# A third half tile in flight in the feed beside causal attention

### What is the reference?

```python
qkv = lora_linear(_layernorm(x), w_attn, b_attn, la_attn, lb_attn)       # 16 heads of 16 channels
att = softmax(where(causal, q @ k.T / 4, -inf)) @ v
x = x + _layernorm(lora_linear(att, w_proj, b_proj, la_proj, lb_proj))
h = _layernorm(x)
for blk in range(3):
    y = _qlora_linear(h, qweights[2 * blk], ...)                          # int4 weights, 256 x 256
    y = _layernorm(y, ln_gamma[blk], ln_beta[blk])
    y = gelu(y)
    y = _qlora_linear(y, qweights[2 * blk + 1], ...)
    h = y + h
x = x + _layernorm(h)
```

### Which lines change?

The buffers zT, hT, u and y of the ordinary tiles become lists of half-tile lanes: two in feed_mem, and a third in qkv_mem, which held the weights of the projections at the start and grows from 1792 to 2048 columns. Half number 2t + k works in lane (2t + k) mod 3, so it follows the half three before it. Small tiles for the norms get six rows in place of four, and each lane has its own semaphores. In the list, the first piece of a projection depends on the result of the half three before; it depended on the last matmul step (not the result) of the same half of the tile before. The quarters of the last tile keep two lanes' buffers, with two semaphore sets of their own. The reads of x still use two slots. The durations and dues of the list are unchanged.

```diff
@@ plan and its helpers
+LANES = 3
+def half_before(t, k, n):
+    j = 2 * t + k - n
+    return (j // 2, j % 2) if j >= 0 else None
+def lane(t, k):
+    return (0, LANES, 1, LANES + 1)[k] if t == NT - 1 else (2 * t + k) % LANES
...
-            found = [(ENDING, t - 1, k, pieces(ENDING, t - 1) - 1)] if 0 < t < NT - 1 else [("evac_fold", FOLDS - 1, 0)] if not t else []
+            prior = half_before(t, k, LANES) if t < NT - 1 else None
+            found = [] if t == NT - 1 else [("result",) + prior] if prior else [("evac_fold", FOLDS - 1, 0)]
...
-            chain = ("result", t - 1, h) if t else None
+            prior = (t - 1, h) if t == NT - 1 else half_before(t, k, LANES)
+            chain = ("result",) + prior if prior else None
...
-                if name == ("sc_att" if t == NT - 1 else "add_x") and t:
-                    found.append(("store", t - 1, h))
+                if name == ("sc_att" if t == NT - 1 else "add_x") and prior:
+                    found.append(("store",) + prior)
@@ attend_and_feed
-        zT, hT = (g["feed_mem"][:, n * NC * TT:(n + 1) * NC * TT].rearrange("p (c t) -> p c t", c=NC) for n in range(2))
-        u, y = (g["feed_mem"][:, n * NB * C:(n + 1) * NB * C].rearrange("p (b c) -> p b c", c=C) for n in range(2, 4))
+        EACH = NC * HT
+        flat = [[g["feed_mem"][:, (2 * n + s) * EACH:(2 * n + s + 1) * EACH] for s in range(2)] + [g["qkv_mem"][:, n * EACH:(n + 1) * EACH]] for n in range(4)]
+        zT, hT = ([m.rearrange("p (c t) -> p c t", c=NC) for m in flat[n]] for n in range(2))
+        u, y = ([m.rearrange("p (b c) -> p b c", c=C) for m in flat[n]] for n in range(2, 4))
...
-        st, mv, tmp = sb("stC", [P, NB, 6]), sb("mvC", [P, NB, 2]), sb("tmpC", [P, 4, NB])
-        rstd, nmr = sb("rstdC", [P, NB]), sb("nmrC", [P, NB])
+        LANE_ROWS = LANES * NB // 2
+        st, mv, tmp = sb("stC", [P, LANE_ROWS, 6]), sb("mvC", [P, LANE_ROWS, 2]), sb("tmpC", [P, 4, LANE_ROWS])
+        rstd, nmr = sb("rstdC", [P, LANE_ROWS]), sb("nmrC", [P, LANE_ROWS])
...
+        def place_in(t, k):
+            return (lane(t, k), 0, NB // 2) if t < NT - 1 else (k // 2, k % 2, 1)
+        def own(buf, t, k):
+            s, b, n = place_in(t, k)
+            return buf[s][:, b:b + n, :]
...
+        def stored_before(eng, t, k):
+            s, _, _ = place_in(t, k)
+            many = sum(lane(*x) == s for x in halves if (x[0] < NT - 1 if t == NT - 1 else x < (t, k)))
+            if many:
+                eng.wait_ge(stored[s], 16 * many)
...
-                        if t:
-                            h = 2 * k // parted(t)
-                            dve.wait_ge(stored[h], 16 * t)
-                        link(k, scaled(t, k, u))
-                        nc.vector.tensor_tensor(xt[:, b, :], xt[:, b, :], y[:, b, :], ALU.add).then_inc(dve_ok[k], 1)
+                        stored_before(dve, t, k)
+                        link(s, scaled(t, k, own(u, t, k)))
+                        nc.vector.tensor_tensor(xt, xt, own(y, t, k), ALU.add).then_inc(dve_ok[s], 1)
@@ build
-        g = dict(ident=sb("ident", [P, P]), qkv_mem=sb("qkv_mem", [P, (NC + NF) * P]), feed_mem=sb("feed_mem", [P, LA_AT + 2 * NB * C]), wpT=sb("wpT", [P, NC, C]),
+        g = dict(ident=sb("ident", [P, P]), qkv_mem=sb("qkv_mem", [P, 4 * NC * HT]), feed_mem=sb("feed_mem", [P, LA_AT + 2 * NB * C]), wpT=sb("wpT", [P, NC, C]),
```

More of the change, by code:

```diff
@@ L196, in weight_buffers @@
              w_late=late[:, 0:(NC + NF) * C].rearrange("p (o i) -> p o i", i=C),
-             la=late[:, LA_AT:].rearrange("p (k i) -> p k i", i=C), lbT_late=g["qkv_mem"],
+             la=late[:, LA_AT:].rearrange("p (k i) -> p k i", i=C), lbT_late=g["qkv_mem"][:, 0:(NC + NF) * P],
              lb=sb("lb_nat", [P, NO, R]), scl=sb("scl", [P, NF, C // GROUP]), cols=sb("cols_nat", [COLS, P]))
@@ L1150, in attend_and_feed @@
         f_ok, dve_ok, act_ok, pool_ok, dve_chain, pool_chain, stored = (
-            [sem(f"{n}{k}") for k in range(4)] for n in ("f_ok", "dve_ok", "act_ok", "pool_ok", "dve_chainC", "pool_chainC", "stored"))
+            [sem(f"{n}{k}") for k in range(LANES + 2)] for n in ("f_ok", "dve_ok", "act_ok", "pool_ok", "dve_chainC", "pool_chainC", "stored"))
         x_halves = d["x"][0].rearrange("(t k b p) c -> t k p b c", k=2, b=NB // 2, p=P)
         out_blocks = d["out"][0].rearrange("(t b p) c -> t p b c", b=NB, p=P)
+        halves = [(t, k) for t in range(NT - 1) for k in range(2)]
         def rows(t, k):
@@ L1163, in toks, with own_t, slots @@
             return slice(k * n, (k + 1) * n)
+        def place_in(t, k):
[3 more added lines that the diff above has]
+            return buf[s][:, b:b + n, :]
+        def own_t(buf, t, k):
+            s, b, n = place_in(t, k)
+            return buf[s][:, :, b * P:(b + n) * P]
+        def slots(t, k):
+            s, b, n = place_in(t, k)
+            return slice(s * (NB // 2) + b, s * (NB // 2) + b + n)
         def bank(name, t, k):
@@ L1187, in inputs_done @@
                 if a in STEPS:
[L1188 removed]
+                    eng.wait_ge(f_ok[lane(t, k)], done[a, t, k])
                 elif a == "x_load":
@@ L1205, in normed @@
         def normed(name, t, k):
-            return in_rows(name, t, k) if t == NT - 1 else u[:, rows(t, k), :]
+            return in_rows(name, t, k) if t == NT - 1 else own(u, t, k)
         with nc.Block() as block:
@@ L1244, in _, with link @@
                         part_done(sp, "result", t, k)
-                        sp.dma_start(out_blocks[t][:, rows(t, k), :], y[:, rows(t, k), :]).then_inc(stored[k], 16)
-                for k in range(4):
-                    sp.wait_ge(stored[k], 16 * (NT if k < 2 else 1))
+                        sp.dma_start(out_blocks[t][:, rows(t, k), :], own(y, t, k)).then_inc(stored[lane(t, k)], 16)
+                for s in range(LANES + 2):
+                    sp.wait_ge(stored[s], 16 * sum(lane(t, k) == s for t in range(NT) for k in range(parted(t))))
             @block.gpsimd
             def _(pool):
[L1251 to L1257, removed]
+                links = [0] * (LANES + 2)
+                def link(s, ins):
+                    links[s] += 1
+                    ins.then_inc(pool_chain[s], 1)
+                    pool.wait_ge(pool_chain[s], links[s])
                 def root(t, k):
-                    b = rows(t, k)
+                    b, s = slots(t, k), lane(t, k)
                     r, w, v = rstd[:, b], tmp[:, 0, b], tmp[:, 1, b]
@@ L1298, in _ @@
                         if name.startswith("rs"):
-                            root(t, k).then_inc(pool_ok[k], 1)
+                            root(t, k).then_inc(pool_ok[lane(t, k)], 1)
                         elif name.startswith("sq"):
-                            nc.gpsimd.tensor_tensor(u[:, rows(t, k), :], zT[:, :, toks(t, k)], zT[:, :, toks(t, k)], ALU.mult).then_inc(pool_ok[k], 1)
-                        else:
-                            mine, xt = y[:, rows(t, k), :], xC[:, t % 2, rows(t, k), :]
-                            nc.gpsimd.tensor_tensor(xt if name == "add_x" else mine, mine, xt, ALU.add).then_inc(pool_ok[k], 1)
+                            z = own_t(zT, t, k)
+                            nc.gpsimd.tensor_tensor(own_t(uT, t, k), z, z, ALU.mult).then_inc(pool_ok[lane(t, k)], 1)
+                        else:
+                            mine, xt = own(y, t, k), xC[:, t % 2, rows(t, k), :]
+                            nc.gpsimd.tensor_tensor(xt if name == "add_x" else mine, mine, xt, ALU.add).then_inc(pool_ok[lane(t, k)], 1)
             @block.scalar
@@ L1323, in _ @@
                             part_done(act, f"pc{m}", t, k)
-                            last = nc.scalar.activation(y[:, rows(t, k), :], y[:, rows(t, k), :], ACT.Tanh)
+                            last = nc.scalar.activation(own(y, t, k), own(y, t, k), ACT.Tanh)
                         else:
-                            act.wait_ge(f_ok[k], done[f"turn{m}", t, k])
+                            act.wait_ge(f_ok[lane(t, k)], done[f"turn{m}", t, k])
                             for c in range(NC):
                                 col = m * NC + c
-                                last = nc.scalar.activation(zT[:, c, toks(t, k)], in_channels(name, t, k)[:, c, :], ACT.Gelu,
+                                last = nc.scalar.activation(own_t(zT, t, k)[:, c, :], in_channels(name, t, k)[:, c, :], ACT.Gelu,
                                                             bias=g["beta"][:, col:col + 1], scale=g["gamma"][:, col:col + 1])
@@ L1334, in _ @@
                         if name == "sc_att":
-                            act.wait_ge(stored[2 * k // parted(t)], 16 * t)
+                            stored_before(act, t, k)
                         src = xC[:, t % 2, rows(t, k), :] if name == "norm_x" else normed(name, t, k)
-                        for j, b in enumerate(range(NB)[rows(t, k)]):
```

(69 more changed lines are left out.)

96 lines of the change are left out of this document (48 added, 48 removed).

### What does the profiler show before the change?

One profiled execution on the slowest core, in us unless ns is written; L12 is line 12 of the kernel. 1 busy time (PEld: TensorE's weight loads), 2 busy tenths in 40 slices (PEclk: granted clock), 3 DMA queues, 4 the chain that ended last, 5 costly groups with the idle time before them and its releaser, 6 DMA issues.

```text
span 1295.6 us, 30567 instructions
## 1 busy us (share of the span) xinstructions
PE 1237.8 (96%) x11725; PEld 551.5 (43%) x11725; DVE 767.5 (59%) x1825; ACT 1109.9 (86%) x1263; POOL 407.2 (31%) x1397
## 2 busy tenths in 40 slices
PE   8997999999999999999999999999999999999866
PEld 6554544334434443444433443333433334333355
DVE  6774226674656665667566564565553565664576
ACT  4664999999999999998999999999998999999533
POOL 3321225342342234223433233222431224231153
PEclk9998999999999999999999999999999999999979
DMA  5984453332432233222333132232332223220000
GB/s 172 313 305 169 138 150 100 121 123 85 131 91 87 70 113 105 88 87 86 100 100 102 53 99 87 71 102 67 113 105 70 66 70 99 70 66 6 22 1 17
DMA packets 68050, 130.14 MB, mean 100 GB/s; under 512 B 14502, under 2 KB 29884, under 8 KB 67900
## 3 DMA queue, kind: packets, MB, share of 16 engines
q1 hardware_dynamic: 63612, 123.88, 30.8%
q10 hardware_dynamic: 4288, 4.26, 1.1%
HBM read 102.94 MB, written 20.97 MB: 96 GB/s over the span
## 4 chain that ended last, share of the span: by engine, by line
PE 69%; DVE 9%; ACT 6%; issue 4%; POOL 2%; DMA 0%; ACTq 0%; DVEq 0%
PE O L1387 31%; PE S L1371 20%; PE F L209 15%; ACT probs L1314 6%; DVE feed_mem L1579 2%; DVE feed_mem L1580 2%; PE F L1437 1%; PE S L1456 1%; DVE stC L1478 1%; DVE feed_mem L1512 1%; DVE tmpC L1496 1%; DVE feed_mem L1569 1%; DVE feed_mem L1578 0%; DVE rstdC L1497 0%; PE S L1454 0%
## 5 line engine op out<-in xcount | busy, mean ns | idle before, releaser
L1314 ACT ACTIVATE probs<-S 128x1024 f32<-128x1024 f32 x1056 | 999.7, 1029 | 78.2 <-PE S L1371 56.6
L1387 PE MATMUL O<-probs,vg 128*32 128x512 f32 (+3 forms) x4608 | 523.9, 564 | 1.4 <-DVE o_turned L1531 1.4
L1371 PE MATMUL S<-q_op,k_op 64*128 64x512 f32 (+3 forms) x2304 | 374.2, 420 | 24.2 <-ACT probs L1314 16.0
L1371 PEld LDWEIGHTS S<-q_op,k_op 64*128 64x128 f32 x2304 | 184.7, 185 | 286.4 <-ACT probs L1314 194.9
L1387 PEld LDWEIGHTS O<-probs,vg 128*32 128x32 f32 x4608 | 117.4, 109 | 203.4 <-issue 190.4
L1266 POOL TENSOR_SCALAR tmpC<-mvC 128x2 f32<-128x2 f32 x84 | 19.8, 235 | 471.3 <-DVE rstdC L1488 470.2
L1293 POOL TENSOR_SCALAR_AFFINE_SELECT probs<-probs 128x512 f32<-128x512 f32 (+1 forms) x160 | 98.7, 624 | 176.1 <-ACT probs L1314 175.7
L1512 DVE TENSOR_SCALAR feed_mem<-feed_mem,rstdC,nmrC 128x256 f32<-128x256 f32 x168 | 77.1, 500 | 120.3 <-POOL nmrC L1277 116.3
L1563 DVE TENSOR_TENSOR feed_mem<-F,bffn 128x512 f32<-128x512 f32 x56 | 38.5, 688 | 139.8 <-PE F L209 139.7
L209 PE MATMUL F<-wfT,feed_mem 128*32 128x256 f32 x1792 | 118.0, 380 | 0.5 <-DVE feed_mem L1582 0.4
L1579 DVE SCALAR_TENSOR_TENSOR feed_mem<-feed_mem 128x512 f32<-128x512 f32 x126 | 102.3, 812 | 7.9 <-DVE feed_mem L1569 4.7
(11 more groups left out here) (174 smaller groups left out, 1073.0 us busy)
## 6 DMA issues: line engine op xcount, KB each, us to landing
k_op<-qk_rows SPq DMA_DIRECT2D x256, 256.0 KB, 3.6
qk_rows<-parts SPq DMA_DIRECT2D x32, 512.0 KB, 4.7
q_op<-qk_rows SPq DMA_DIRECT2D x128, 128.0 KB, 3.0
k_op<-qk_rows SPq DMA_DIRECT2D x48, 128.0 KB, 2.6
x_in<-in_L_attn_x ACTq DMA_DIRECT2D x8, 512.0 KB, 5.2
feed_mem<-in_L_attn_x SPq DMA_DIRECT2D x16, 256.0 KB, 2.9
attT<-o_div SPq DMA_DIRECT2D x126, 32.0 KB, 2.2
out<-feed_mem SPq DMA_DIRECT2D x14, 256.0 KB, 2.4
```

Of the source, the lines that this page charges most:

```text
L1314: nc.scalar.activation(probs[:, n % NP, :, :], S[:, n % NS, :, :], ACT.Exp, scale=SCALE).then_inc(exp_ok, 1)
L1371: last = nc.tensor.matmul(S[:, n % NS, a, at:at + TT - q0], k_op[mine, c % RING, pair, k0:k0 + P], q_op[mine, v % QS, pair, q0:TT], start= ...
L1387: last = nc.tensor.matmul(O[h * STRIP:(h + 1) * STRIP, q0:TT], vg[:, kb, col:col + STRIP], probs[:, n % NP, a, at:at + TT - q0], start=fir ...
```

### How long did it take before?

| what | before |
| --- | --- |
| median of three runs | 1297.34 us |
| profiled execution, span | 1295.6 us |
| TensorE busy | 1237.8 us (96%) |
| ScalarE busy | 1109.9 us (86%) |
| VectorE busy | 767.5 us (59%) |
| GpSimd busy | 407.2 us (31%) |
| exponentials (L1314) | 1056, 999.7 us busy |
| ScalarE idle before an exponential, after scores (L1371) | 56.6 us |

### What was expected?

It took TensorE to set the pace, ScalarE following closely, and two lanes to limit the feed. 14 to 18 us of idle filled, against 10 to 14 us idle at the end, gave about 4 us net: 1293 us, range 1282 to 1305.

### Did it help?

The kernel needs nearly the same time, 0.21% less.

The kernel after takes 1295.26 us (median of 20 runs, 1294.06 to 1296.10), the kernel before 1297.23 us (20 runs, 1296.07 to 1299.79). The ratio is 0.9979 with a 95% interval of 0.9973 to 0.9986, so it is faster by about 0.2%, 2 us by the medians. The profiled executions span 1293.1 and 1295.6 us.

The account below looks back on a forecast made before the run.

Parts of the forecast that it names:

- Faster, by about 4 us.: Whole kernel: net gain about 4 us, to 1293 us; faster by over 0.2% had chance 0.52, within 0.2% 0.18.
- The third lane fills TensorE's idle moments.: In the attention: a ready half gives TensorE feed work when it now stands behind an exponential; 20 to 30 us idle.
- the release of F: At the projections: F is no longer held while an evacuation waits for an earlier result; no size given.
- 14 to 18 us of idle will be filled.: In the attention: half to two thirds of TensorE's 20 to 30 us idle, including what modelled ends hide, gets filled.
- The quiet end is 70 to 100 us long and idles 10 to 14 us.: End of attention, without feed after it ends near 1120 to 1150 us: TensorE idles about 0.4 us of each 2.82.
- Attention is slowed and the time isn't won back: Rival: overdue feed precedes the products, slowing attention for 800 us, for 1303 us; slower by over 0.2% had chance 0.30.
- The tail stays.: After the attention: the last tile's tail was to stay as it is.

Follow-up runs that it names:

- run 1035: Not a label of a run: in the kernel after, ScalarE has by 1200 us executed 1035 exponentials, against 1041 in the kernel before.

### Why was the prediction right on the time and wrong on the cause?

**The main cause.** The change draws a new order of the same pieces on TensorE and VectorE, and the time follows, roughly, how long TensorE stands idle in that order. Over eleven kernels with the same work, those in which it is idle 12.5 to 14.8 us from 200 to 1200 us took 1288.3 to 1291.6 us, and those with 16.0 to 22.0 us took 1295.3 to 1301.4 us. The idle time is 19.3 us before and 16.2 us after; the attention ends 1.7 us earlier and the tail is 0.8 us shorter, together the 2.5 us between the profiled executions. Neither part of the change has an effect of its own that holds from one order to another. The listing rule alone (a projection is listed behind the earlier half's result, not its last matmul step) took the kernel from 1297 to 1288.3 us (idle 13.6 us). With the model's delay between engines at 0.14 us in place of 0.15, which does nothing but redraw the order, the kernel before took 1291.6 us and the rule made it 1301.4 us (idle 13.9 and 19.0 us). The third lane on top of the rule cost 6.3 us at 0.15 and gained 3.8 us at 0.14; with the old rule it cost 1.6 us at 0.15. So the measured 2 us are 8 to 9 us won by the rule and 6 to 7 us lost by the lane on top of it, or, taken the other way round, 1.6 us lost by the lane and 3.4 us won by the rule on top of that. The parts don't simply add up.

**The clock's share.** TensorE is idle 3.0 us less from 200 to 1200 us, and the profiled execution of the kernel before lost 1.7 us of full clock in 970:980 (granted 0.83), the one after none there. Together that would be 4.7 us, but the attention ends 1.7 us earlier. Of the rest 0.8 us is more idle time after 1200 us (0.9 us against 0.1), and 2.2 us stand in TensorE's modelled busy time, where no row separates them. So idle time ranks the orders but doesn't give single microseconds. Nor is the clock the whole of the 2 us: executions with a mean granted clock of 0.990 took 1294.1 to 1295.6 us after and 1296.2 to 1296.5 us before.

**Faster, by about 4 us.** The prediction was 1293 us in 1282 to 1305, the measurement is 1295.3 us. The direction and the range held. The gain was 2 us, half the forecast. That it came so near was luck: 4 us was the difference of two terms, 14 to 18 us won and 10 to 14 us lost, and of these the profiled execution shows about 3 us and 1 us.

**"The third lane fills TensorE's idle moments."** This was the step that carried the gain, and as a cause it failed. With the third lane and the old rule the kernel took 1298.6 us and TensorE idled 22.0 us, more than before; with the new rule the lane raised the idle time from 13.6 to 16.2 us at the delay of 0.15 us and lowered it from 19.0 to 16.0 us at 0.14. The prediction gave the release of F, the feed's PSUM bank, by the rule one sentence and no price; in this order the rule had the larger part.

**"14 to 18 us of idle will be filled."** This term was mis-sized. Visible idle in the 1000 us fell by 3.1 us. What the modelled ends of matmuls hide could not be read from the rows, and putting a share of it into the sum had no ground.

**"The quiet end is 70 to 100 us long and idles 10 to 14 us."** There is a quiet end, but both its length and its rate of idle time were mis-sized. Tile 6 is projected from 987 us, 77 us earlier than before, as forecast. But its feed then takes 203 us and not 160 as before; it shares F and VectorE with a half of tile 5, whose result comes at 1130.5 us. The last result is at 1189.6 us and the quiet end 34 us long. In it TensorE is idle 0.9 us, under 0.1 us in each 2.82 us and not the 0.4 us of the sum, which no row had shown. With the projections of tile 6 held back to the 880th of the 1056 exponentials, and the list up to there that of the kernel after, it took 1291.2 us, 4.0 us less, and TensorE's idle time from 1000 to 1200 us fell from 3.7 to 1.8 us. Whether the early placing of tile 6 or the redrawn order behind it cost the 4.0 us is not shown.

**"Attention is slowed and the time isn't won back", 1303 us.** It did not come to this, but it began: by 1200 us ScalarE has run 1035 exponentials against 1041 before, and TensorE has 7.7 us more of work into F behind it. The last products then need no feed in front of them.

**"The tail stays."** It did, within 0.8 us.

**My second theory fell too.** After the rule alone had given 1288.3 us I took the freed F for the cause. F waits after a projection for 25.6 us before and 2.8 us with the rule. But the kernel before with the delay at 0.14 us holds F for 34.2 us and takes 1291.6 us, and its partner with the rule holds it for 7.9 us and takes 1301.4. The length for which F is held does not set the time.

**What goes with idle time in an order.** In windows of 20 us from 200 to 1200 us, the kernel after has 10 in which VectorE is busy for 15 us or more; TensorE idles 6.5 us in them, 0.65 us each, and 9.7 us in the other 40, 0.24 each. In the slowest order (two lanes, new rule, delay 0.14 us) two such windows lose 4.7 us. There VectorE works at two halves in turn, and TensorE has 2.9 and 2.2 us of work into F in the two windows, where the mean from 600 to 800 us is 5.0 us in 20. That a busy VectorE is the cause is not isolated. Here is one place of idle time before, in the timelines of TensorE and ScalarE (start, length, instruction, idle time before it):

```profile
970.03 0.50 PE L1371 MATMUL S<-q_op,k_op 64*128 64x512 f32 x2
972.21 0.50 PE L1371 MATMUL S<-q_op,k_op 64*128 64x512 f32 x2 [1.68 <-ACT probs L1314]
...
970.61 0.63 ACT L1324 ACTIVATE feed_mem<-feed_mem 128x512 f32<-128x512 f32 x1 [0.91 <-DVE feed_mem L1580]
971.15 4.66 ACT L1314 ACTIVATE probs<-S 128x1024 f32<-128x1024 f32 x5
```

The tanh of a feed half stands in ScalarE's list ahead of an exponential and waits 0.91 us for VectorE; the exponential comes late, and TensorE idles 1.68 us. It is the same window in which the clock fell to a granted 0.83. The Trainium skill, page "PSUM — Partial Sum Buffer", section "Engine vs sequencer instructions", says that the queues of ScalarE, VectorE and GpSimd are strictly first in, first out; the trace agrees, the exponential does not pass the tanh.

**What stays open.** Visible idle ranks most of the eleven kernels but not all: three lanes with the first feed piece due at 25 pairs of units in place of 24 have 17.5 us and the latest end of attention, 1231.5 us. The clock explains a part of it. Each line gives a window and its length, then the busy time of TensorE, its weight loads, VectorE, ScalarE and GpSimd, then the granted clock, the DMA share and GB/s:

```profile
870.00:880.00 10.00, 9.17 (x90) 4.08 (x92) 8.22 (x15) 8.02 (x9) 1.04 (x1) 0.83 0.40 120
980.00:990.00 10.00, 7.91 (x72) 3.20 (x74) 7.95 (x14) 7.36 (x9) 0.65 (x1) 0.83 0.13 39
```

That is 3.4 us of full clock lost in this execution of 1302.4 us, where the median of the kernel is 1298.7 us. Why exactly one order makes halves coincide and another doesn't was not isolated. Whether three lanes are worse on average can't be told: with the new rule, three orders of three lanes gave 1295.3, 1297.6 and 1298.7 us, and one with tile 6 held back 1291.2; three orders of two lanes gave 1288.3, 1290.6 and 1301.4.

### What carries over to other kernels?

Where a list of work is drawn by a model, a change to the rules of the list redraws all of it. Redraw it a few times with a constant that has no meaning on the chip, before and after, and take the scatter as the smallest effect that can be credited to the change: here it was 12 us, and the effect 2 us. Undo each half of a change alone, since a small net effect can be two large ones against each other, and repeat that in another order, since here their signs turned over; and if one order is good, keep it for that and not for the story behind it.

### What did the hardware show that was not expected?

Two kernels with the same list on all engines, both with two lanes and the new rule, ended their attention 3.2 us apart in the profiled executions (1217.7 and 1220.9 us), and TensorE's clock accounts for it. They differ only in how the buffers and semaphores are laid out, and their medians lie 0.7 us apart. Windows of 10 us, with the same columns, of the one whose clock fell:

```profile
240.00:250.00 10.00, 8.55 (x84) 3.28 (x76) 7.92 (x14) 7.30 (x9) 0.95 (x1) 0.83 0.08 22
...
1150.00:1160.00 10.00, 8.10 (x66) 2.60 (x58) 9.61 (x14) 8.74 (x10) 4.00 (x4) 0.92 0.10 34
1160.00:1170.00 10.00, 10.00 (x114) 4.50 (x114) 3.07 (x6) 8.50 (x10) 0.00 (x0) 0.91 0.07 15
```

The same windows of the other:

```profile
240.00:250.00 10.00, 8.59 (x98) 3.60 (x94) 9.14 (x16) 8.98 (x12) 0.85 (x1) 1.00 0.25 72
...
1150.00:1160.00 10.00, 8.09 (x88) 3.26 (x88) 9.58 (x15) 8.90 (x10) 2.33 (x3) 1.00 0.03 9
1160.00:1170.00 10.00, 10.00 (x114) 4.03 (x110) 3.60 (x10) 9.41 (x12) 0.14 (x1) 1.00 0.06 13
```

TensorE is idle 1.9 us in 1150:1160 in both. In one execution the granted clock then falls to half (1.2 in place of 2.4 GHz) for a part of the windows, in the other it doesn't. A granted 0.83, 0.92 and 0.91 over 10 us each is 3.4 us of full clock lost ((0.17 + 0.08 + 0.09) x 10), about the 3.2 us between the ends. The Trainium skill, page "TensorE: Matmul & The Clock Gate", section "What's actually happening", says that the clock has these two states and that the number of matmuls at a kernel's start that run at the lower one varies from run to run. The pair agrees on the two states, and here the difference comes in the middle of a stage that is otherwise at full clock. So the 1.9 us of idle time in 1150:1160 cost one execution 1.9 us and the other up to 3.6 us, with 1.7 us of clock lost behind it (0.08 + 0.09, times 10).
